# Loading x for two chunks at a time by 4 KB rows, with six table gathers ahead of each load

## The chip, the cores and the metric

The kernel runs on one core of one Trainium2 chip. The time is the device time of one execution in microseconds (us): 480.72 us as the median of three runs (479.46 to 482.99).

The core has five engines that run side by side and meet only at semaphores: TensorE (PE in the rows, with PEld for its weight loads), VectorE (DVE), ScalarE (ACT), GpSimd (POOL) and SyncE (SP). Transfers are issued from the queues of SP, ACT and POOL and are moved by 16 DMA engines that all queues share.

## The reference

A batch of B = 512 samples has 39 ids each; every id picks a row of 16 floats from its table. The 39 rows of a sample go through two layers of pairwise products and a small network:

```python
e = jnp.stack([tbl_0[ids[:, 0]], ..., tbl_38[ids[:, 38]]], axis=1)
z0 = jnp.einsum('bid,bjd->bdij', x0, x0).reshape(B, D, F0 * F0)
cur0 = jax.nn.relu(jnp.einsum('bdk,kl->bld', z0, W0))
next_h, direct0 = jnp.split(cur0, 2, axis=1)
z1 = jnp.einsum('bid,bjd->bdij', x0, next_h).reshape(B, D, F0 * Fk)
cur1 = jax.nn.relu(jnp.einsum('bdk,kl->bld', z1, W1))
result = jnp.concatenate([direct0, cur1], axis=1)
z = jnp.sum(result, axis=-1)
h = jnp.concatenate([z, dense_ctx], axis=1)
h = jnp.maximum(h @ W_top1 + b_top1, 0.0)
h = jnp.maximum(h @ W_top2 + b_top2, 0.0)
y = h @ W_top3
```

Here x0 is e, F0 = 39 fields, D = 16, and each layer has 128 outputs of which 64 of the first layer (next_h, Fk = 64) feed the second.

## The kernel before

The batch is cut into CH = 16 chunks of 32 samples. A chunk is a matrix of 39 rows (the fields) by NC = 512 columns (32 samples times 16), in float32. Each chunk passes these stages:

- **Gather.** POOL issues ten indirect transfers (`gather`, line 187). Each fetches 128 table rows of 64 bytes into `e`, which has two slots (chunk number modulo 2).
- **Store.** When all ten have landed, SP issues five transfers (lines 167 and 172) that write the chunk from `e` to a DRAM matrix `x_rows[c]` of 2 KB rows, one row per field.
- **Load by index.** POOL issues five indirect transfers (`load_x`, line 197), one for each of the POS = 5 positions. Each reads 128 rows of 2 KB, picked by a fixed list, so that each of the 128 partitions holds the five fields it needs. Their target `x` has XS = 3 slots; a slot is used again once the last product of the chunk three before is done (line 195).
- **Layer 0.** VectorE multiplies pairs of positions (`product0`, lines 378, 384, 386) in U0 = 4 units, TensorE contracts them with `w0_sum` (line 227: 7 products of 128 x 512, 14 records in the trace).
- **h.** ScalarE applies relu (line 324) and issues four transfers that spread the 64 rows of h over the partitions (line 331).
- **Layer 1.** VectorE multiplies x by h in U1 = 10 units (`product1`, line 395) and TensorE contracts each (line 239, 40 records). The products lie in a ring of RING = 4 units, so VectorE is at most four units ahead of TensorE.

The sums over the 16 columns are taken by VectorE (lines 402 and 408). A network of three layers ends the program: its first 480 columns are computed between the last units of the last chunk, and 32 columns at the very end.

The order of the units is written out by hand: of chunk c, units 0 to 2 of layer 1 come first (L0_AT = 3), then the four units of layer 0 of chunk c+1, then units 3 to 9 of layer 1 of chunk c. So x of chunk c+1 is first needed by VectorE's line 378 after the third layer 1 unit of chunk c.

POOL's order is a loop over the chunks: load x of chunk c, then the last six gathers of chunk c+1, then the first AHEAD = 4 gathers of chunk c+2 (lines 211 to 216). SP serves the chunks in order, each behind a wait for that chunk's ten gathers.

## Time and profile before

| what | value |
|---|---|
| median of three runs | 480.72 us (479.46 to 482.99) |
| the profiled execution's own time | 483.52 us |
| its span in the trace | 481.4 us |
| TensorE busy | 410.8 us (85%), 936 records |
| VectorE busy | 291.8 us (61%) |
| GpSimd busy | 296.4 us (62%) |
| mean granted TensorE clock | 0.957 of full |
| mean busy share of the DMA queue of POOL's transfers | 17.2% |

The span is from the first to the last instruction. A row of a timeline gives start, duration, engine, line, operation, the tiles written and read, and in brackets how long the engine was idle just before it and what ended that wait. A GpSimd transfer is shown for the time in which GpSimd prepares it; its landing is a later event. A granted clock of 1.00 is 2.4 GHz and 0.50 is 1.2 GHz; a share between them is a mean over a stretch.

### The profile page before, as it was taken

To read this page: it belongs to the slowest core of one execution; us is meant where nothing else is said; L and a number is where in the kernel's file an instruction comes from. 1 tells how busy PE (TensorE), PEld (TensorE's weight loads), DVE (VectorE), ACT (ScalarE), POOL (GpSimd) and SP (SyncE) were. 2 spreads that over 40 slices of the span, in tenths; PEclk is the share of its full clock that TensorE was granted. 3 is DMA by queue.
4 is the path that set the end of the run, shared out by engine and by line. 5 is a ranking of instruction groups with operands and counts; after the bars stand their busy time and mean duration, and the time that the engine had idled before them with its cause. 6 is when DMAs were issued, how large, how long until landed. Compare 5 with 4: busy or idle time off the path is not lost.

```text
span 481.4 us, 2826 instructions
## 1 busy us (share of the span) xinstructions
PE 410.8 (85%) x936; PEld 179.5 (37%) x936; DVE 291.8 (61%) x275; ACT 26.6 (6%) x47; POOL 296.4 (62%) x246
## 2 busy tenths in 40 slices
PE   0042896998989899979999898999798999989997
PEld 0021342443434343434444343434343434334444
DVE  1042583849577576847784957768484859388410
ACT  1000000000000000000000000000000000000112
POOL 5775786758785757867785777577776756300000
PEclk9996998899989899998999998999999999989999
DMA  8135353253525353542624352635453353414000
GB/s 281 17 112 98 112 95 114 40 142 52 127 63 99 112 98 110 95 116 30 179 40 127 65 122 71 117 91 100 111 96 112 58 151 55 113 46 81 1 0 0
DMA packets 26960, 43.92 MB, mean 91 GB/s; under 512 B 7825, under 2 KB 13025, under 8 KB 26818
## 3 DMA queue, kind: packets, MB, share of 16 engines
q10 hardware_dynamic: 10896, 18.77, 20.6%
q0 software_dynamic: 11520, 22.30, 17.2%
q1 hardware_dynamic: 4530, 2.68, 1.9%
q8 instruction: 7, 0.11, 0.1%
q14 instruction: 7, 0.06, 0.0%
HBM read 25.66 MB, written 1.28 MB: 56 GB/s over the span
## 4 chain that ended last, share of the span: by engine, by line
POOL 41%; DMA 22%; issue 15%; PE 11%; SPq 9%; DVE 0%; POOLq 0%; ACT 0%; DVEq 0%
POOL e L187 24%; POOL x L197 17%; DMA x_rows<-e 11%; DMA e<-table,rows_sb 10%; PE acc L239 6%; SPq L167 6%; SPq L172 3%; PE acc L260 2%; PE acc L227 2%; PE h_ps L250 2%; DMA x<-x_rows,index_sb 1%; DMA starts_sb<-table_starts 0%; PE acc L269 0%; DVE prod L378 0%; POOLq L73 0%
## 5 line engine op out<-in xcount | busy, mean ns | idle before, releaser
L239 PE MATMUL acc<-prod,w_sb 128*128 128x512 f32 x640 | 279.9, 596 | 8.5 <-DVE prod L395 8.5
L187 POOL DMA_INDIRECT e<-table,rows_sb x160 | 209.7, 1311 | 48.7 <-issue 48.2
L395 DVE TENSOR_TENSOR prod<-x,h 128x1024 f32<-128x1024 f32 x160 | 192.6, 1223 | 56.0 <-PE acc L239 26.7
L239 PEld LDWEIGHTS acc<-prod,w_sb 128*128 128x128 f32 x640 | 122.2, 191 | 163.3 <-issue 162.3
L227 PE MATMUL acc<-prod,w_sum 128*128 128x512 f32 x224 | 115.3, 673 | 59.4 <-DVE prod L378 59.4
L197 POOL DMA_INDIRECT x<-x_rows,index_sb x80 | 85.8, 1072 | 73.1 <-DMA x_rows<-e 53.6
L378 DVE TENSOR_TENSOR prod<-x 128x1024 f32<-128x1024 f32 x48 | 56.9, 1227 | 102.9 <-DMA x<-x_rows,index_sb 102.9
L227 PEld LDWEIGHTS acc<-prod,w_sum 128*128 128x128 f32 x224 | 47.0, 216 | 126.8 <-issue 118.0
L324 ACT ACTIVATE h_direct<-acc 128x512 f32<-128x512 f32 x16 | 9.6, 597 | 245.7 <-PE acc L227 245.7
L408 DVE TENSOR_REDUCE zin_b<-cur 128x32 f32<-128x512 f32 x16 | 10.9, 679 | 14.6 <-ACT cur L338 14.6
L338 ACT ACTIVATE cur<-acc 128x512 f32<-128x512 f32 x16 | 9.6, 597 | 172.6 <-PE acc L239 172.6
L402 DVE TENSOR_REDUCE zin_a<-h_direct 64x32 f32<-64x512 f32 x16 | 10.9, 683 | 0.5
L386 DVE TENSOR_TENSOR prod<-x 64x512 f32<-64x512 f32 x16 | 11.0, 689 | 0.2
L384 DVE TENSOR_TENSOR prod<-x 64x512 f32<-64x512 f32 x16 | 10.8, 676 | 0.0
L260 PE MATMUL acc<-h_sb,wt_sb 128*128 128x480 f32 (+1 forms) x32 | 8.6, 421 | 0.0
L415 DVE TENSOR_TENSOR w_sum<-w_ij,w_ji 128x896 f32<-128x896 f32 x1 | 1.1, 1092 | 9.0 <-DMA w_ji<-w0b 9.0
L260 PEld LDWEIGHTS acc<-h_sb,wt_sb 128*128 128x128 f32 x32 | 4.9, 191 | 3.5 <-issue 3.5
L250 PE MATMUL h_ps<-zin_b,wt_b 128*128 128x480 f32 (+1 forms) x16 | 4.5, 422 | 0.6 <-DVE zin_b L408 0.6
L250 PE MATMUL h_ps<-zin_a,wt_a 128*128 128x480 f32 (+1 forms) x16 | 4.4, 416 | 0.0
L345 ACT ACTIVATE h_sb<-h_ps,b_sb 128x480 f32<-128x480 f32 (+1 forms) x8 | 3.6, 474 | 13.7 <-PE h_ps L250 13.3
L250 PEld LDWEIGHTS h_ps<-zin_a,wt_a 128*128 128x128 f32 x16 | 2.6, 191 | 2.2 <-issue 2.2
L250 PEld LDWEIGHTS h_ps<-zin_b,wt_b 128*128 128x128 f32 x16 | 2.5, 190 | 2.4 <-issue 1.7
(12 smaller groups left out, 8.5 us busy)
## 6 DMA issues: line engine op xcount, KB each, us to landing
h<-h_direct ACTq DMA_DIRECT2D x64, 256.0 KB, 5.9
e<-table,rows_sb POOLq DMA_INDIRECT x160
w_sb<-w SPq DMA_DIRECT2D x1, 1280.0 KB, 9.0
x<-x_rows,index_sb POOLq DMA_INDIRECT x80, 3.6
x_rows<-e SPq DMA_DIRECT2D x48, 24.4 KB
wt_sb<-wt ACTq DMA_DIRECT2D x1, 512.0 KB, 8.3
x_rows<-e SPq DMA_DIRECT2D x32, 2.5 KB
w_ij<-w0a ACTq DMA_DIRECT2D x1, 448.0 KB, 3.8
```

Of the source, the lines that this page charges most:

```text
L167: sp.dma_start(x_rows[c][0:F, first:first + GATHERS * D], e[r * F:(r + 1) * F, c % 2, :]).then_inc(x_stored[c % 2], 16)
L172: sp.dma_start(x_rows[c][:, first:first + D].rearrange("(j k) d -> j k d", k=TAIL_F), e[TAIL_P:TAIL_END, c % 2, at:at + TAIL_F * D].rearra ...
L187: pool.indirect_dma_start(out=e[:, c % 2, k * D:(k + 1) * D], out_offset=None, in_=table, in_offset=bass.IndirectOffsetOnAxis(ap=rows_sb[: ...
L197: pool.indirect_dma_start(out=x[:, c % XS, a, :], out_offset=None, in_=x_rows[c][0:F, :], in_offset=bass.IndirectOffsetOnAxis(ap=index_sb[ ...
L227: ins = nc.tensor.matmul(acc0[c % 2][:, :], w0_sum[:, t, :], prod[:, u % RING, n, :], start=(t == 0), stop=(t == TILES0 - 1))
L239: ins = nc.tensor.matmul(acc1[c % 2][:, :], w1_sb[:, t, :], prod[:, u % RING, n, :], start=(t == 0), stop=(t == TILES1 - 1))
L250: ins = nc.tensor.matmul(h1_ps[m][:, lo:hi], w[:, cols], z[:, lo:hi], start=(half == 0), stop=(half == 1))
L260: ins = nc.tensor.matmul(h2_ps[m][:, lo:hi], wt2_sb[:, k, m * P:(m + 1) * P], h1_sb[:, k, lo:hi], start=(k == 0), stop=(k == M1 - 1))
L378: nc.vector.tensor_tensor(prod[:, u % RING, :, :], x[:, c % XS, own, :].unsqueeze(1).broadcast_to([P, 2, NC]), others, ALU.mult).then_inc( ...
L386: nc.vector.tensor_tensor(prod[HALF:P, u % RING, 0, :], x[HALF:P, c % XS, 0, :], rest[HALF:P, :], ALU.mult).then_inc(prod_ready, 1)
L395: nc.vector.tensor_tensor(prod[:, u % RING, :, :], x[:, c % XS, a, :].unsqueeze(1).broadcast_to([P, 2, NC]), h[:, c % 2, 2 * q:2 * q + 2, ...
L402: nc.vector.tensor_reduce(zin_a[NF1:P, c * SB:(c + 1) * SB], h_direct[NF1:P, c % 2, :].rearrange("p (b d) -> p b d", d=D), AX_X, ALU.add). ...
```

## The change

From chunk 2 on, chunks 2m and 2m+1 are written side by side into one DRAM matrix `x_pair[m]` with rows of 4 KB, and one load by index (`load_pair`, five transfers of 128 rows of 4 KB) brings both. It is issued once both chunks are stored and, from the pair m = 2 on, once the last product of the pair two before is done. `x` has two slots of a pair each instead of three of a chunk. Chunks 0 and 1 are still loaded one by one, into the two halves of slot 0; chunk 1 has semaphores of its own (`x1_in`). AHEAD goes from 4 to 6: six gathers of the chunk after next stand ahead of a load and four behind it. What VectorE and TensorE compute, and in which order, stays.

```diff
--- before.py
+++ after.py
@@ -58,9 +58,10 @@
 TILES0 = 2 * U0 - 1
 TILES1 = POS * HB
 L0_AT = 3
-AHEAD = 4
+AHEAD = 6
 RING = 4
-XS = 3
+XS = 2
+PC = 2 * NC
 H1, H2 = 512, 256
 M1, M2 = H1 // P, H2 // P
 DENSE = 16
@@ -96,8 +97,11 @@
         b2_sb = sb("b2_sb", [P, M2])
 
         e = sb("e", [P, 2, GATHERS * D])
-        x_rows = [nc.dram_tensor(f"x_rows{c}", [FR, NC], F32, kind="Internal").ap() for c in range(CH)]
-        x = sb("x", [P, XS, POS, NC])
+
+        x_rows = [nc.dram_tensor(f"x_rows{c}", [FR, NC], F32, kind="Internal").ap() for c in range(2)]
+        x_pair = [None] + [nc.dram_tensor(f"x_pair{m}", [FR, PC], F32, kind="Internal").ap()
+                           for m in range(1, CH // 2)]
+        x = sb("x", [P, XS, POS, PC])
         h_direct = sb("h_direct", [P, 2, NC])
         h = sb("h", [P, 2, HB, NC])
         prod = sb("prod", [P, RING, 2, NC])
@@ -124,6 +128,7 @@
         gathered = [sem(f"gathered{s}") for s in range(2)]
         x_stored = [sem(f"x_stored{s}") for s in range(2)]
         x_in = [[sem(f"x_in{s}_{a}") for a in range(POS)] for s in range(XS)]
+        x1_in = [sem(f"x1_in{a}") for a in range(POS)]
         h_in = [[sem(f"h_in{s}_{q}") for q in range(HB // 2)] for s in range(2)]
         w0_ready = sem("w0_ready")
         prod_ready = sem("prod_ready")
@@ -150,6 +155,10 @@
         def unit1(c, k):
             return U0 + c * (U0 + U1) + k + (U0 if k >= L0_AT and c + 1 < CH else 0)
 
+        def x_at(c):
+            m, first = c // 2, c % 2 * NC
+            return x[:, m % XS, :, first:first + NC]
+
         GATHERED = 16 * GATHERS
         X_STORED = 16 * (PARTS + 2)
         H_IN = 16 * 2
@@ -162,15 +171,16 @@
             sp.dma_start(w1_sb[:, :, :], w1).then_inc(w1_in, 16)
             for c in range(CH):
                 sp.wait_ge(gathered[c % 2], GATHERED * (c // 2 + 1))
+                rows = x_rows[c] if c < 2 else x_pair[c // 2][:, c % 2 * NC:(c % 2 + 1) * NC]
                 for r in range(PARTS):
                     first = r * GATHERS * D
-                    sp.dma_start(x_rows[c][0:F, first:first + GATHERS * D],
+                    sp.dma_start(rows[0:F, first:first + GATHERS * D],
                                  e[r * F:(r + 1) * F, c % 2, :]).then_inc(x_stored[c % 2], 16)
                 for n in range(2):
                     first = (PARTS * GATHERS + n) * D
                     at = n * TAIL_F * D
                     sp.dma_start(
-                        x_rows[c][:, first:first + D].rearrange("(j k) d -> j k d", k=TAIL_F),
+                        rows[:, first:first + D].rearrange("(j k) d -> j k d", k=TAIL_F),
                         e[TAIL_P:TAIL_END, c % 2, at:at + TAIL_F * D].rearrange("j (k d) -> j k d", d=D),
                     ).then_inc(x_stored[c % 2], 16)
             sp.wait_ge(y_ready, len(COLS))
@@ -190,14 +200,23 @@
                     ).then_inc(gathered[c % 2], 16)
 
             def load_x(c):
-                pool.wait_ge(x_stored[c % 2], X_STORED * (c // 2 + 1))
-                if c >= XS:
-                    pool.wait_ge(prod_ready, unit1(c - XS, U1 - 1) + 1)
+                pool.wait_ge(x_stored[c], X_STORED)
                 for a in range(POS):
                     pool.indirect_dma_start(
-                        out=x[:, c % XS, a, :], out_offset=None, in_=x_rows[c][0:F, :],
+                        out=x_at(c)[:, a, :], out_offset=None, in_=x_rows[c][0:F, :],
                         in_offset=bass.IndirectOffsetOnAxis(ap=index_sb[:, a:a + 1], axis=0),
-                    ).then_inc(x_in[c % XS][a], 16)
+                    ).then_inc(x1_in[a] if c else x_in[0][a], 16)
+
+            def load_pair(m):
+                for n in range(2):
+                    pool.wait_ge(x_stored[n], X_STORED * (m + 1))
+                if m >= XS:
+                    pool.wait_ge(prod_ready, unit1(2 * (m - XS) + 1, U1 - 1) + 1)
+                for a in range(POS):
+                    pool.indirect_dma_start(
+                        out=x[:, m % XS, a, :], out_offset=None, in_=x_pair[m][0:F, :],
+                        in_offset=bass.IndirectOffsetOnAxis(ap=index_sb[:, a:a + 1], axis=0),
+                    ).then_inc(x_in[m % XS][a], 16)
 
             pool.wait_ge(ids_in, 32)
             for n, cols in enumerate((slice(0, GATHERS), slice(GATHERS, CH * GATHERS))):
@@ -209,7 +228,10 @@
             pool.wait_ge(index_in, 16)
             gather(1, 0, AHEAD)
             for c in range(CH):
-                load_x(c)
+                if c < 2:
+                    load_x(c)
+                elif c % 2:
+                    load_pair(c // 2)
                 if c + 1 < CH:
                     gather(c + 1, AHEAD, GATHERS)
                 if c + 2 < CH:
@@ -368,22 +390,27 @@
                     dve.wait_ge(contracted, u - RING + 1)
 
             def product0(c, k):
-                for a in ((0, 1, 2), (3,), (), (REST,))[k]:
-                    dve.wait_ge(x_in[c % XS][a], 16 * (c // XS + 1))
+                if c < 2 or c % 2 == 0:
+                    for a in ((0, 1, 2), (3,), (), (REST,))[k]:
+                        if c == 1:
+                            dve.wait_ge(x1_in[a], 16)
+                        else:
+                            m = c // 2
+                            dve.wait_ge(x_in[m % XS][a], 16 * (m // XS + 1))
                 u = unit0(c, k)
                 room(u)
                 if k < U0 - 1:
                     (own, first), (_, second) = PAIRS0[k]
-                    others = x[:, c % XS, first:second + 1:second - first, :]
+                    others = x_at(c)[:, first:second + 1:second - first, :]
                     nc.vector.tensor_tensor(
                         prod[:, u % RING, :, :],
-                        x[:, c % XS, own, :].unsqueeze(1).broadcast_to([P, 2, NC]), others,
+                        x_at(c)[:, own, :].unsqueeze(1).broadcast_to([P, 2, NC]), others,
                         ALU.mult).then_inc(prod_ready, 1)
                 else:
-                    rest = x[:, c % XS, REST, :]
+                    rest = x_at(c)[:, REST, :]
                     nc.vector.tensor_tensor(prod[0:HALF, u % RING, 0, :], rest[0:HALF, :],
                                             rest[0:HALF, :], ALU.mult)
-                    nc.vector.tensor_tensor(prod[HALF:P, u % RING, 0, :], x[HALF:P, c % XS, 0, :],
+                    nc.vector.tensor_tensor(prod[HALF:P, u % RING, 0, :], x_at(c)[HALF:P, 0, :],
                                             rest[HALF:P, :], ALU.mult).then_inc(prod_ready, 1)
 
             def product1(c, k):
@@ -394,7 +421,7 @@
                 room(u)
                 nc.vector.tensor_tensor(
                     prod[:, u % RING, :, :],
-                    x[:, c % XS, a, :].unsqueeze(1).broadcast_to([P, 2, NC]),
+                    x_at(c)[:, a, :].unsqueeze(1).broadcast_to([P, 2, NC]),
                     h[:, c % 2, 2 * q:2 * q + 2, :], ALU.mult).then_inc(prod_ready, 1)
 
             def sum_direct(c):
```

On POOL the order of the instructions moves. This is POOL's list of the kernel before, from the first gathers of chunk 1 to the load of chunk 1. `e<-table` is a gather, `x<-x_rows` one of the five transfers of a load:

```order
L187 DMA e<-table,rows_sb 128x16 [waits index_in,rows_ready]
L187 DMA e<-table,rows_sb 128x16 x3
L197 DMA x<-x_rows,index_sb 128x512 [waits x_stored0]
L197 DMA x<-x_rows,index_sb 128x512 x4
L187 DMA e<-table,rows_sb 128x16 x6
L187 DMA e<-table,rows_sb 128x16 [waits x_stored0]
L187 DMA e<-table,rows_sb 128x16 x3
L197 DMA x<-x_rows,index_sb 128x512 [waits x_stored1]
```

And this is the same place after the change:

```order
L197 DMA e<-table,rows_sb 128x16 [waits index_in,rows_ready]
L197 DMA e<-table,rows_sb 128x16 x5
L205 DMA x<-x_rows,index_sb 128x512 [waits x_stored0]
L205 DMA x<-x_rows,index_sb 128x512 x4
L197 DMA e<-table,rows_sb 128x16 x4
L197 DMA e<-table,rows_sb 128x16 [waits x_stored0]
L197 DMA e<-table,rows_sb 128x16 x5
L205 DMA x<-x_rows,index_sb 128x512 [waits x_stored1]
```

Six gathers of chunk 1 now stand ahead of the load of chunk 0 where there were four, and four follow it where there were six.

The second place is the steady part. Before, POOL went from the load of chunk 3 (the first with a wait on the products) to that of chunk 4 in this way:

```order
L197 DMA x<-x_rows,index_sb 128x512 [waits prod_ready,x_stored1]
L197 DMA x<-x_rows,index_sb 128x512 x4
L187 DMA e<-table,rows_sb 128x16 x6
L187 DMA e<-table,rows_sb 128x16 [waits x_stored1]
L187 DMA e<-table,rows_sb 128x16 x3
L197 DMA x<-x_rows,index_sb 128x512 [waits prod_ready,x_stored0]
```

After, from the load of the first pair (chunks 2 and 3) to that of the second pair (chunks 4 and 5):

```order
L216 DMA x<-x_pair,index_sb 128x1024 x4
L197 DMA e<-table,rows_sb 128x16 x4
L197 DMA e<-table,rows_sb 128x16 [waits x_stored1]
L197 DMA e<-table,rows_sb 128x16 x9
L197 DMA e<-table,rows_sb 128x16 [waits x_stored0]
L197 DMA e<-table,rows_sb 128x16 x5
L216 DMA x<-x_pair,index_sb 128x1024 [waits prod_ready,x_stored1,x_stored0]
```

Twenty gathers now stand between two loads, where ten stood, and each load serves two chunks. Between chunk 1's load and the first pair's stand the same twenty rows (four gathers of chunk 2, ten of chunk 3 and six of chunk 4), and the first pair's load waits only for the stores.

## Rows read from the trace of the kernel before

**Rows 1.** The page: span, busy shares, and the chain that ended last.

```profile
span 481.4 us, 2826 instructions
...
PE 410.8 (85%) x936; PEld 179.5 (37%) x936; DVE 291.8 (61%) x275; ACT 26.6 (6%) x47; POOL 296.4 (62%) x246
...
POOL 41%; DMA 22%; issue 15%; PE 11%; SPq 9%; DVE 0%; POOLq 0%; ACT 0%; DVEq 0%
```

**Rows 2.** Waits: engine, line, releaser, us in total, times, longest.

```profile
DVE prod L378 <- DMA x<-x_rows,index_sb: 102.9, 18, 16.8
...
POOL x L197 <- DMA x_rows<-e: 53.6, 16, 9.1
```

**Rows 3.** Timeline of TensorE: start, us, work, idle time before it.

```profile
46.54 7.33 PE L239 MATMUL acc<-prod,w_sb 128*128 128x512 f32 x12 [8.53 <-DVE prod L395]
55.52 6.28 PE L227 MATMUL acc<-prod,w_sum 128*128 128x512 f32 x14 [1.65 <-DVE prod L378]
...
82.71 8.87 PE L227 MATMUL acc<-prod,w_sum 128*128 128x512 f32 x14 [3.75 <-DVE prod L378]
...
224.15 17.33 PE L239 MATMUL acc<-prod,w_sb 128*128 128x512 f32 x40
241.32 6.17 PE L227 MATMUL acc<-prod,w_sum 128*128 128x512 f32 x14
247.33 17.33 PE L239 MATMUL acc<-prod,w_sb 128*128 128x512 f32 x40
...
430.57 20.76 PE L239 MATMUL acc<-prod,w_sb 128*128 128x512 f32 x48
```

**Rows 4.** Timeline of GpSimd, first 110 us.

```profile
22.48 0.94 POOL L197 DMA_INDIRECT x<-x_rows,index_sb  x1 [0.36 <-DMA x_rows<-e]
...
36.04 0.94 POOL L187 DMA_INDIRECT e<-table,rows_sb  x1 [0.30 <-issue]
...
46.58 1.77 POOL L197 DMA_INDIRECT x<-x_rows,index_sb  x1 [4.61 <-DMA x_rows<-e]
...
54.38 1.90 POOL L187 DMA_INDIRECT e<-table,rows_sb  x1 [0.30 <-issue]
...
74.91 0.94 POOL L197 DMA_INDIRECT x<-x_rows,index_sb  x1 [2.46 <-DMA x_rows<-e]
...
77.41 0.95 POOL L197 DMA_INDIRECT x<-x_rows,index_sb  x1 [0.30 <-issue]
...
88.85 0.94 POOL L187 DMA_INDIRECT e<-table,rows_sb  x1 [0.30 <-issue]
...
100.35 1.90 POOL L197 DMA_INDIRECT x<-x_rows,index_sb  x1 [4.97 <-DMA x_rows<-e]
```

**Rows 5.** Timeline of VectorE: layer 0 products of chunks 0 and 2.

```profile
28.81 3.55 DVE L378 TENSOR_TENSOR prod<-x 128x1024 f32<-128x1024 f32 x3 [16.77 <-DMA x<-x_rows,index_sb]
...
81.34 3.49 DVE L378 TENSOR_TENSOR prod<-x 128x1024 f32<-128x1024 f32 x3 [7.73 <-DMA x<-x_rows,index_sb]
```

**Rows 6.** Lines of GpSimd: busy us, mean ns, idle before.

```profile
L187 POOL DMA_INDIRECT e<-table,rows_sb x160 | 209.7, 1311 | 48.7 <-issue 48.2 <-POOL rows_sb L204 0.6
L197 POOL DMA_INDIRECT x<-x_rows,index_sb x80 | 85.8, 1072 | 73.1 <-DMA x_rows<-e 53.6 <-issue 19.5
```

**Rows 7.** Stretches: length, busy us by engine, granted clock, DMA share, GB/s.

```profile
core 0: us, PE busy (x) PEld busy (x) DVE busy (x) ACT busy (x) POOL busy (x), PEclk, DMA share, GB/s
82.71:91.42 8.71, 8.71 (x15) 3.71 (x15) 7.04 (x8) 0.00 (x0) 6.88 (x7) 0.70 0.08 10
...
54.38:72.76 18.38, 17.25 (x40) 7.71 (x41) 16.45 (x16) 0.60 (x1) 15.33 (x10) 1.00 0.43 84
```

**Rows 8.** DMA: POOL's queue, issues with KB and median us to landing.

```profile
q0 software_dynamic: 11520, 22.30, 17.2%
...
h<-h_direct ACTq DMA_DIRECT2D x64, 256.0 KB, 5.9
...
x<-x_rows,index_sb POOLq DMA_INDIRECT x80, 3.6
```


## Prediction

> **What bounds the kernel now.** I read the page first. TensorE is busy for 85% of the span, yet the chain of work that ended last runs through GpSimd for 41% and through transfers for 22%, and through TensorE for only 11% [rows 1]. The table of waits says what that means: VectorE waited 102.9 us for x to land, and GpSimd waited 53.6 us at the load for the stores of the chunk [rows 2]. TensorE's timeline shows the cost. Once, x came in time: there 40 layer 1 records and 14 layer 0 records follow each other without a gap from 224.15 to 247.33, so TensorE needs 17.17 + 6.01 = 23.18 us a chunk [rows 3]. But the first 40-record run after chunk 2's layer 0 starts at 91.42 (the end of the first stretch of [rows 7]) and that after chunk 15's at 430.57 [rows 3]: 339.15 / 13 = 26.1 us a chunk. GpSimd's loop is the slower one: ten gathers at 1.31 us and five loads at 1.07 us, each with 0.30 us of issue behind it, are 16.1 + 6.9 = 23.0 us [rows 4, 6], and the wait for the stores adds 53.6 / 16 = 3.35 us [rows 2]. That makes 26.3 us, the pace that is seen. So TensorE is the next bound, 2.9 us a chunk below this one.
>
> Part of the 26.1 us is clock. After 3.75 us idle the 14 records at 82.71 took 8.71 us to the next run instead of 6.01, at a mean granted clock of 0.70 [rows 3, 7]. It goes away with the gap that causes it.
>
> **AHEAD 4 to 6.** From the start of a chunk's last gather to the start of its load it is 46.58 - 36.04 = 10.5 us to 100.35 - 88.85 = 11.5 us [rows 4]: landing, five stores by SP, their landing. Six gathers and the last one's own turn are 7 x 1.61 = 11.3 us, so this wait is nearly covered; four covered 8.1 us. The price is at the start: two more gathers stand ahead of chunk 0's load, with VectorE idle at 1.25 us each (0.95 + 0.30, rows 4), so that load moves from 22.48 to about 24.9 and layer 0 of chunk 0 from 28.81 [rows 5] to 31.2. Chunk 1's last gather stays near 36.0 (five loads from 24.9 to 31.2, three gathers more), so its load stays at 46.6. TensorE's first layer 1 run moves from 46.54 to 49.0, lasts 7.3 us and ends at 56.3, where chunk 1's layer 0 stood at 55.5 [rows 3]: 0.8 us late.
>
> **One load for two chunks.** In the steady state a pair needs 20 gathers and 5 loads instead of 20 and 10. The trace has no 4 KB row, so the loads are bounded. GpSimd's time for a gather of 64-byte rows and for a load of 2 KB rows is the same 0.94 us with VectorE idle [rows 4], so bytes seem not to count: 0.94 us is the lower bound and twice that, 1.88 us, the upper. I take the lower, since 32 times the bytes changed nothing. A pair is then 20 x 1.61 + 5 x 1.37 = 39.1 us against 46.4 us of TensorE. VectorE will be denser, though, and GpSimd is slower beside it: ten gathers took 18.38 us while VectorE was busy for 16.45 of them [rows 7], 1.84 us each. By that row the pair is 25 x 1.84 = 46.0 us, still under 46.4. At TensorE's pace VectorE would be busy for about 291.8 / 16 = 18.2 of 23.2 us, 79% against 90% in that stretch, so I expect near 41 us and TensorE as the bound.
>
> **What the pair costs.** Chunk 2 must now wait for chunk 3. After chunk 1's load, ten gathers run from 54.38 to 72.76 as before [rows 4, 7]; then come the last four of chunk 3 (72.8 to 78.2, VectorE soon idle) and six of chunk 4 (to 85.7). Chunk 3's last gather starts at 76.9, its stores are in 10.5 us later, at 87.4, and there the first pair's load starts, where chunk 2's stood at 74.91 [rows 4]. The third transfer goes out at 89.9 and before it took 81.34 - 77.41 = 3.9 us from there to VectorE's product [rows 4, 5]. For 4 KB rows I add the transfer: the queue's 17.2% of 481.4 us over 80 loads is at most 1.03 us each [rows 1, 8], so the doubling costs from 0.6 (most of that share taken by other work) to 2.7 us (three transfers at 2.07 us against a pitch of 1.25: 1.6 us of backlog and 1.03). I take 1.2. VectorE starts at 95.0, TensorE 1.4 us later (82.71 - 81.34), at 96.4: 13.7 us later than now.
>
> The Trainium skill, "DMA: Bandwidth & Descriptors", section "Anatomy of one DMA", gives a GpSimd transfer 2.0 us and its bytes at 436 GB/s, which would be 2.6 us for 256 KB where this trace has a median of 3.6, and 0.6 us more for 512 KB; by it the sum would be 0.6 us shorter.
>
> **Is the second pair in time?** The first load ends at 93.7, twenty gathers at 1.61 to 1.84 us end at 126 to 131, and the chunk 5 stores are in at about the same time. With three transfers and the landing x is there by 133 to 139. VectorE wants it for layer 0 of chunk 4 at about 144. From then on the load is released by the last product of the pair two before, which is a chunk and three units (28 us) ahead of need, against some 9 us for the load. The waiting load holds back the twenty gathers behind it, but they have 46.4 us for 39 to 46 us of work, and the pair after next is all that needs them. SP's stores keep their order.
>
> **The sum.** Layer 0 of chunk 2 starts at 96.4, takes 8.7 us (the clock drops in the longer gap) and the 40-record run starts at 105.1. Thirteen chunks at 23.18 are 301.3 us: 406.4. From 430.57 to the end it is 50.8 us now [rows 1, 3], with TensorE hardly waiting: 457.2 us of span against 481.4, so 24.2 us less (339.15 - 301.3 = 37.8 gained, 13.7 paid). The profiled execution took 483.52 us, 2.8 above the median. Taken off it is 459.3, taken off the median 456.5. I predict 457.
>
> **The rivals.**
> 1. GpSimd stays the bound, a little faster. A transfer of 4 KB rows takes it 1.88 us, the upper bound, and all gathers stand at 1.84 with their gap, so a pair takes 20 x 1.84 + 5 x 2.18 = 47.7 us. For: GpSimd prepares every row, and it was at 1.84 beside a dense VectorE. Against: bytes did not count from 64 to 2048. Time: 105.1 + 6 x 47.7 + 23.2 + 50.8 = 465 us of span.
> 2. The burst hurts. Five transfers of 512 KB in 8 us meet the four transfers of h, which take 5.9 us to land now [rows 8]. TensorE does seven units (12 us) between the end of layer 0 and the first use of h, so about 5 us of cover. If h comes 7 us late once a pair, TensorE loses 2 us, and if x's landing adds the backlog of 2.7 us at the first pair, the span is 457.2 + 7 x 2 + 1.5 = 473 us. Against: in the steady state the load starts about when the transfers of h have landed.
> 3. Slower than before: each GpSimd transfer waits out a VectorE product. At 1.90 + 0.30 us [rows 4] for all 25, a pair takes 55 us and the span is 105.1 + 6 x 55 + 23.2 + 50.8 = 509 us. It decides from 50.4 us a pair, 2.0 us a transfer. For: 0.94 us beside an idle VectorE and 1.84 with its gap beside a busy one. Against: the mean of all 160 gathers is 1.31, and TensorE's waits leave VectorE idle for a fifth. The Trainium skill, "SBUF — State Buffer", section "SBUF: two separate sides", has VectorE in some modes lock GpSimd out of a shared port so that it cannot write a transfer's descriptors until the instruction ends. By that rule a denser VectorE slows every gather; the trace agrees in direction, with 0.94 against 1.54 us.
> 4. The steady gain comes but the pair's start costs all of it: it would need 38 us at the first pair, against 13.7 worked out, or a second pair that is late by 24. That is no change.
>
> **Chances.** The forecast 0.76, rival 1 0.10, rival 2 0.08, rival 3 0.03, rival 4 0.03. The likeliest case alone runs from 452 (first pair's load at 85.7, 0.6 us for the bytes, a clock that returns earlier) to 463 (a second pair 5 us late). To leave out no more than 2 in 10 the range reaches to 469, which takes in rivals 1 and part of 2. One per cent, 4.8 us, is about what a measurement of this kernel can tell from no change. Faster by over 1%: 0.92, within 1%: 0.05, slower: 0.03.
>
> **What the changed profile would show.** The wait of VectorE's layer 0 for x falls from 102.9 us to about 45: 19 ahead of chunk 0 (16.8 now and the 2.4 of the two gathers), some 5 ahead of chunk 1 and 20 ahead of chunk 2. TensorE's 40-record runs after chunk 2 start every 23.2 us with a granted clock of 1.00. GpSimd's loads of 4 KB rows take 0.95 us beside an idle VectorE, and its idle time moves to the wait for products. The chain that ended last is TensorE from about 96 us on. I am wrong if layer 0 of chunk 4 or 6 waits for x, if gathers cost 2 us each with their gap, if TensorE waits for h, or if the first pair's products start far from 95.

## The result and the profile after

The changed kernel takes 455.0 us (median of four runs, 453.06 to 455.72) against 481.37 us for the kernel before beside it: a ratio of 0.9447, with a 95% interval from 0.940 to 0.9495. Predicted were 457 us, with a range from 452 to 469. The profiled execution took 455.36 us, with a span of 453.2.

The page of the changed kernel, with the same lines as [rows 1]: span, busy shares, chain that ended last by engine.

```profile
span 453.2 us, 2757 instructions
...
PE 398.2 (88%) x936; PEld 177.6 (39%) x936; DVE 295.5 (65%) x275; ACT 26.6 (6%) x47; POOL 259.6 (57%) x211
...
PE 79%; POOL 14%; issue 4%; DMA 2%; DVE 0%; ACT 0%; DVEq 0%
```

TensorE now makes up 79% of the chain, where GpSimd and the transfers made up 63%.

TensorE's timeline (start, duration, work, idle time before it), to be set beside [rows 3]. L261 is layer 1, L249 layer 0.

```profile
61.87 17.33 PE L261 MATMUL acc<-prod,w_sb 128*128 128x512 f32 x40
91.12 9.23 PE L249 MATMUL acc<-prod,w_sum 128*128 128x512 f32 x14 [11.93 <-DVE prod L405]
100.18 17.33 PE L261 MATMUL acc<-prod,w_sb 128*128 128x512 f32 x40
117.35 6.17 PE L249 MATMUL acc<-prod,w_sum 128*128 128x512 f32 x14
123.36 17.33 PE L261 MATMUL acc<-prod,w_sb 128*128 128x512 f32 x40
...
401.46 20.76 PE L261 MATMUL acc<-prod,w_sb 128*128 128x512 f32 x48
```

From 100.18 to 401.46 thirteen chunks pass in 301.28 us, 23.18 us each; before it was 339.15 us, 26.1 each. No row after 91.12 has an idle time until the small network at the end, and each chunk is 40 + 14 records back to back.

The waits of the same kernel (engine, line, releaser, us in total, times, longest), for [rows 2].

```profile
POOL x L216 <- DVE prod L422: 23.8, 3, 14.5
DVE prod L422 <- DMA h<-h_direct: 21.8, 12, 11.4
DVE prod L405 <- DMA x<-x_rows,index_sb: 20.9, 2, 19.3
DVE prod L405 <- DMA x<-x_pair,index_sb: 16.2, 2, 15.9
```

VectorE waits 37.1 us for x instead of 102.9, in four waits, all ahead of chunks 0, 1 and 2: 19.3 us, 1.5 us and 16.2 us. GpSimd's wait for the stores (53.6 us before) is gone from the loads; a wait for the last product of an older pair stands there now, at three of the seven pair loads.

GpSimd's timeline up to the first pair's load (L216), beside [rows 4].

```profile
35.59 0.99 POOL L197 DMA_INDIRECT e<-table,rows_sb  x1 [0.30 <-issue]
...
44.36 0.95 POOL L205 DMA_INDIRECT x<-x_rows,index_sb  x1 [0.30 <-issue]
...
50.77 1.55 POOL L197 DMA_INDIRECT e<-table,rows_sb  x1 [0.30 <-issue]
...
71.35 1.34 POOL L197 DMA_INDIRECT e<-table,rows_sb  x1 [0.30 <-issue]
...
81.21 0.94 POOL L216 DMA_INDIRECT x<-x_pair,index_sb  x1 [0.30 <-issue]
...
83.70 0.93 POOL L216 DMA_INDIRECT x<-x_pair,index_sb  x1 [0.30 <-issue]
```

And VectorE's two waits that matter, for x of chunk 2 and for h of chunk 3:

```profile
89.75 1.23 DVE L405 TENSOR_TENSOR prod<-x 128x1024 f32<-128x1024 f32 x1 [15.90 <-DMA x<-x_pair,index_sb]
...
133.71 2.36 DVE L422 TENSOR_TENSOR prod<-x,h 128x1024 f32<-128x1024 f32 x2 [3.77 <-DMA h<-h_direct]
```

### The profile page after: what moved, and what is told of

Read it like the earlier page. It is cut to its first block, busy times and chain, and to the rows that moved or that the text cites. A ratio compares the mean times of both kernels' runs of the same rounds, so it can differ in the third digit from the quotient of the medians.

```text
span 453.2 us, 2757 instructions
## 1 busy us (share of the span) xinstructions
PE 398.2 (88%) x936; PEld 177.6 (39%) x936; DVE 295.5 (65%) x275; ACT 26.6 (6%) x47; POOL 259.6 (57%) x211
## 4 chain that ended last, share of the span: by engine, by line
PE 79%; POOL 14%; issue 4%; DMA 2%; DVE 0%; ACT 0%; DVEq 0%
PE acc L261 56%; PE acc L249 19%; POOL e L197 11%; POOL x L205 2%; PE acc L282 2%; PE h_ps L272 2%; DMA x<-x_pair,index_sb 1%; DMA starts_sb<-table_starts 1%; PE acc L291 0%; POOL x L216 0%; DVE prod L405 0%; POOL rows_sb L223 0%; DVE zin_b L435 0%; ACT cur L360 0%; ACT h_sb L371 0%
## 5 line engine op out<-in xcount | busy, mean ns | idle before, releaser
L261 PE MATMUL acc<-prod,w_sb 128*128 128x512 f32 x640 | 280.0, 596 | 8.3 <-DVE prod L422 8.3
L197 POOL DMA_INDIRECT e<-table,rows_sb x160 | 201.7, 1261 | 48.7 <-issue 47.9
L261 PEld LDWEIGHTS acc<-prod,w_sb 128*128 128x128 f32 x640 | 122.2, 191 | 163.2 <-issue 163.1
L249 PE MATMUL acc<-prod,w_sum 128*128 128x512 f32 x224 | 103.5, 615 | 44.3 <-DVE prod L405 44.3
L405 DVE TENSOR_TENSOR prod<-x 128x1024 f32<-128x1024 f32 x48 | 58.2, 1224 | 51.6 <-DMA x<-x_rows,index_sb 20.9
L249 PEld LDWEIGHTS acc<-prod,w_sum 128*128 128x128 f32 x224 | 44.1, 198 | 100.6 <-issue 99.3
L216 POOL DMA_INDIRECT x<-x_pair,index_sb x35 | 47.4, 1354 | 33.5 <-DVE prod L422 23.8
L205 POOL DMA_INDIRECT x<-x_rows,index_sb x10 | 9.6, 962 | 3.0 <-issue 3.0
L367 ACT ACTIVATE h_sb<-h_ps,b_sb 128x480 f32<-128x480 f32 (+1 forms) x8 | 3.6, 474 | 13.7 <-PE h_ps L272 13.3
(13 smaller groups left out, 11.3 us busy)
```

The costliest lines, as they stand in the source:

```text
L197: pool.indirect_dma_start(out=e[:, c % 2, k * D:(k + 1) * D], out_offset=None, in_=table, in_offset=bass.IndirectOffsetOnAxis(ap=rows_sb[: ...
L205: pool.indirect_dma_start(out=x_at(c)[:, a, :], out_offset=None, in_=x_rows[c][0:F, :], in_offset=bass.IndirectOffsetOnAxis(ap=index_sb[:, ...
L216: pool.indirect_dma_start(out=x[:, m % XS, a, :], out_offset=None, in_=x_pair[m][0:F, :], in_offset=bass.IndirectOffsetOnAxis(ap=index_sb[ ...
L249: ins = nc.tensor.matmul(acc0[c % 2][:, :], w0_sum[:, t, :], prod[:, u % RING, n, :], start=(t == 0), stop=(t == TILES0 - 1))
L261: ins = nc.tensor.matmul(acc1[c % 2][:, :], w1_sb[:, t, :], prod[:, u % RING, n, :], start=(t == 0), stop=(t == TILES1 - 1))
L405: nc.vector.tensor_tensor(prod[:, u % RING, :, :], x_at(c)[:, own, :].unsqueeze(1).broadcast_to([P, 2, NC]), others, ALU.mult).then_inc(pr ...
```

## Experiments

The times are medians; every run stands beside runs of the kernel before on the same chip, and the ratio is to those. The last three columns are read from the trace of one execution of each.

| kernel | us | ratio (95% interval) | 40-record run after chunk 2's layer 0 starts at | to the run after chunk 15's | per chunk |
|---|---|---|---|---|---|
| before | 481.37 | 1 | 91.42 | 339.15 | 26.1 |
| changed | 455.0 | 0.945 (0.940 to 0.950) | 100.18 | 301.28 | 23.18 |
| AHEAD 6 alone | 454.83 | 0.941 (0.934 to 0.948) | 86.69 | 315.51 | 24.3 |
| pairs, AHEAD 4 | 457.25 | 0.951 (0.943 to 0.959) | 101.54 | 301.27 | 23.18 |
| pairs from chunk 4 | 455.75 | 0.947 (0.941 to 0.953) | 86.11 | 315.88 | 24.3 |
| pair by ten transfers | 466.22 | 0.968 (0.962 to 0.973) | 100.99 | 310.22 | 23.9 |

The 24.3 us in two rows are not of one kind: with AHEAD 6 alone the time is lost a little at a time, while with pairs from chunk 4 every chunk takes 23.18 us but for one gap, whose cost the mean spreads over thirteen.

### AHEAD 6 alone

```diff
 (the kernel before)
-AHEAD = 4
+AHEAD = 6
```

> The kernel before with one number changed, AHEAD from 4 to 6; x is still loaded chunk by chunk with 2 KB rows in three slots. My theory (GpSimd's loop sets the pace as long as it is longer than TensorE's 23.18 us, and a load covered by seven gathers no longer waits for the stores): gathers at 1.26 + 0.30 us and loads at 1.35 + 0.30 us, as they stand in the trace after the change, make a loop of 15.6 + 8.3 = 23.9 us, 0.7 above TensorE. Chunk 2 isn't held up by chunk 3, so its 40-record run starts near 85 instead of 100, and the drift of 0.7 us over 13 chunks costs up to 9 us: 437 to 447 us, faster than the whole change. Rival (the pair loads are what brings the gain, since the ten loads of a pair keep GpSimd behind): the pace stays at 25 us or more a chunk and the time is 465 us or more. Second rival: the wait for the stores comes back because the stores land later under load: 450 to 460 us, with a wait of 1 to 2 us ahead of each load.

Measured: 454.83 us. This is the largest finding of the study: one number brings the whole gain, with chunk-by-chunk loads and 2 KB rows. But it isn't the 437 to 447 us that I expected. TensorE's timeline of this kernel:

```profile
63.51 17.33 PE L239 MATMUL acc<-prod,w_sb 128*128 128x512 f32 x40
...
86.69 17.33 PE L239 MATMUL acc<-prod,w_sb 128*128 128x512 f32 x40
...
156.21 17.33 PE L239 MATMUL acc<-prod,w_sb 128*128 128x512 f32 x40
174.33 6.25 PE L227 MATMUL acc<-prod,w_sum 128*128 128x512 f32 x14 [0.79 <-DVE prod L378]
180.41 17.33 PE L239 MATMUL acc<-prod,w_sb 128*128 128x512 f32 x40
199.97 6.25 PE L227 MATMUL acc<-prod,w_sum 128*128 128x512 f32 x14 [2.23 <-DVE prod L378]
...
402.20 20.76 PE L239 MATMUL acc<-prod,w_sb 128*128 128x512 f32 x48
```

Chunk 2 isn't held up (86.69 where the change has 100.18), and four chunks run at 23.18 us. Then idle times of 0.8 to 2.3 us stand ahead of eight of the last ten layer 0 runs: GpSimd has fallen behind. Its loop over five chunks, from one load to the load five later, in a table of stretches (length, busy us and count by engine, granted clock, DMA share, GB/s), and then the gathers (L187) and the loads (L197) of the same stretch alone:

```profile
core 0: us, PE busy (x) PEld busy (x) DVE busy (x) ACT busy (x) POOL busy (x), PEclk, DMA share, GB/s
165.73:291.19 125.46, 118.68 (x275) 51.58 (x274) 91.19 (x88) 5.97 (x10) 102.60 (x75) 1.00 0.47 101
```

```profile
165.73:291.19 125.46, 74.22 (x50) 1.00 0.47 101
```

```profile
165.73:291.19 125.46, 28.38 (x25) 1.00 0.47 101
```

The loop is 125.46 / 5 = 25.1 us. A gather took 74.22 / 50 = 1.48 us and a load 28.38 / 25 = 1.14 us, each with 0.30 us of issue: 10 x 1.78 + 5 x 1.44 = 25.0. So neither rival holds. The time lies in the second rival's range of 450 to 460 us, but not for its reason: GpSimd waited for the stores once in this kernel, for 10 us ahead of the last load, when nothing was left to do. The loop is longer than my 23.9 us because I took the turns from the changed kernel, where gathers were 1.26 us on the mean, and TensorE sets the pace there. Here GpSimd sets it: its loads fall mostly into VectorE's wait for x, its gathers beside the products.

### The pairs with AHEAD 4

```diff
 (the changed kernel)
-AHEAD = 6
+AHEAD = 4
```

> The changed kernel with AHEAD put back to 4. My theory: a pair load then waits 2 us for the stores (9.9 us from the last gather's start, five turns of 1.56 cover 7.8), so GpSimd needs about 42 us a pair, still under TensorE's 46.4; the steady runs keep 23.2 us a chunk and only the start moves. 451 to 457 us. Rival (six gathers ahead carry much of the gain): GpSimd falls behind, TensorE waits for x at every pair, 460 us or more.

Measured: 457.25 us, 0.25 us above the range that I gave. The pace after the start is as expected:

```profile
29.86 9.31 PE L249 MATMUL acc<-prod,w_sum 128*128 128x512 f32 x14 [29.86 <-DVE prod L405]
...
93.48 8.22 PE L249 MATMUL acc<-prod,w_sum 128*128 128x512 f32 x14 [14.53 <-DVE prod L405]
```

Chunk 0 starts 2.5 us earlier than in the changed kernel (29.86 against 32.34), chunk 2 2.4 us later (93.48 against 91.12), and from there on the pace is 23.18 us. The wait for the stores is not as I told it, 2 us at each load: GpSimd was idle for 1.5 us ahead of the first pair's load, for 4.5 us ahead of the fourth's and for 0.5 us or less ahead of the second's and the third's, and the last three waited for products. Behind the first pair TensorE has no idle time. With pairs, six gathers ahead bring chunk 2's 40-record run 1.4 us forward (100.18 against 101.54); the medians differ by 2.3 us, but their intervals overlap, so that these runs don't tell it from nothing. So the two parts of the change are two remedies for the same trouble, and either brings nearly all of the gain: 5.9% by AHEAD alone, 4.9% by the pairs alone, 5.5% by both.

### Pairs from chunk 4 on

```diff
 (the changed kernel)
+FIRST = 4
...
-                rows = x_rows[c] if c < 2 else x_pair[c // 2][:, c % 2 * NC:(c % 2 + 1) * NC]
+                rows = x_rows[c] if c < FIRST else x_pair[c // 2][:, c % 2 * NC:(c % 2 + 1) * NC]
...
-                if c < 2:
+                if c < FIRST:
                     load_x(c)
```

> The changed kernel with chunks 2 and 3 also loaded one by one with 2 KB rows (into the two halves of slot 1); pairs begin with chunks 4 and 5. My theory: the 11.9 us that TensorE waits ahead of chunk 2 are not a fault of the start but the price of the step from single loads to pairs, ten more gathers that stand ahead of the first pair. The wait moves to chunk 4 and is about as long: TensorE idle 10 to 15 us there, 451 to 457 us in all. Rival (the start itself is what costs, because GpSimd is behind after the first chunks and catches up later): no wait of over 3 us at chunk 4 and 440 to 446 us.

Measured: 455.75 us, and the wait is where my theory puts it. Here 139.29 is layer 0 of chunk 4; a run of 40 records stands just ahead of it.

```profile
109.28 17.33 PE L262 MATMUL acc<-prod,w_sb 128*128 128x512 f32 x40
139.29 7.93 PE L250 MATMUL acc<-prod,w_sum 128*128 128x512 f32 x14 [12.68 <-DVE prod L406]
147.06 17.33 PE L262 MATMUL acc<-prod,w_sb 128*128 128x512 f32 x40
```

TensorE is idle for 12.68 us at chunk 4 and not at chunk 2. The gap is the price of going from single loads to pairs, wherever that is done: ten more gathers stand ahead of the first pair.

### The pair by ten transfers of 2 KB rows

```diff
 (the changed kernel, load_pair)
-                    pool.indirect_dma_start(
-                        out=x[:, m % XS, a, :], out_offset=None, in_=x_pair[m][0:F, :],
+                    for n in range(2):
+                        pool.indirect_dma_start(
+                            out=x[:, m % XS, a, n * NC:(n + 1) * NC], out_offset=None,
+                            in_=x_half[2 * m + n][0:F, :],
```

> The changed kernel with its order and its waits, but each pair is brought by ten transfers with 2 KB rows (two matrices a pair) instead of five with 4 KB rows. So it undoes the merging alone. My theory: what merging saves is GpSimd's turns. 20 x 1.56 + 10 x 1.6 = 47.2 us a pair against TensorE's 46.4: GpSimd becomes the bound again by some 0.8 us a pair, and the first pair's products start about 1.5 us later. 455 to 461 us. Rival (GpSimd's turns are not what counts once the loads stand well ahead): within 1 us of the changed kernel. Second rival (GpSimd's turn grows with the bytes): the transfers of 2 KB rows are shorter than those of 4 KB rows, and it is as fast or faster.

Measured: 466.22 us, 5 us above the range that I gave, in the direction of my theory. GpSimd's timeline: the first of ten loads, the first of the twenty gathers behind them, and the first load of the next pair.

```profile
176.55 1.41 POOL L217 DMA_INDIRECT x<-x_half,index_sb  x1 [0.30 <-issue]
...
191.64 1.88 POOL L197 DMA_INDIRECT e<-table,rows_sb  x1 [0.30 <-issue]
...
224.59 1.41 POOL L217 DMA_INDIRECT x<-x_half,index_sb  x1 [0.31 <-issue]
```

A pair takes 224.59 - 176.55 = 48.0 us, 15.1 for the ten loads and 32.95 for the twenty gathers (1.65 a turn, where I had put 1.56). That is 1.7 us over TensorE's 46.35, and TensorE's thirteen chunks took 310.2 us, 8.9 more, which is nearly all of the 10.1 us between the two spans (463.3 and 453.2). So merging saves GpSimd five turns a pair, and in this order of the loads that decides. Set beside AHEAD 6 alone, which has the same transfers in another order and takes 454.83 us, the order of the pairs without the merging costs 11 us.

### How much room GpSimd has

```diff
 (the changed kernel, end of gather)
+                if c >= 1 and end == GATHERS:
+                    for k in range(EXTRA):
+                        if c >= 2:
+                            pool.wait_ge(spare_in[k], 16 * (c - 1))
+                        pool.indirect_dma_start(
+                            out=spare[:, k, :], out_offset=None, in_=table,
```

> The changed kernel with two more table gathers after each chunk's ten (chunks 1 to 15), into a tile that nothing reads: four more turns of GpSimd a pair. My theory (GpSimd has 46.4 - 40 = 6.4 us to spare a pair once the pairs run): 4 x 1.6 us just fit. Only the start pays, since six of them stand ahead of the first pair's load: 8 to 9 us, and at most 0.5 us a pair after it. 462 to 467 us. Rival (there is no slack, GpSimd or the queue of its transfers is close to its limit all the way): 6.4 us a pair more, 500 us.

> The same with four more gathers a chunk, eight a pair. My theory: 40 + 12.8 = 52.8 us a pair, GpSimd is the bound again by 6.4 us a pair, so TensorE's 40-record runs come in pairs with a gap of about 6 us between pairs. 17 us at the start and six times 6.4 us: 505 to 515 us. Rival (slack is larger than the row of idle time says): under 490 us.

Measured: 465.4 us with two more gathers a chunk and 503.9 us with four (two timed runs each; the first is in the range that I gave, the second 1.1 us under it). TensorE's timeline of the first, layer 0 of chunk 2 and the only later row with an idle time:

```profile
101.52 8.97 PE L260 MATMUL acc<-prod,w_sum 128*128 128x512 f32 x14 [22.55 <-DVE prod L416]
...
336.57 6.25 PE L260 MATMUL acc<-prod,w_sum 128*128 128x512 f32 x14 [0.29 <-DVE prod L416]
```

And of the second, layer 0 of chunks 2, 4 and 6:

```profile
108.77 9.13 PE L260 MATMUL acc<-prod,w_sum 128*128 128x512 f32 x14 [27.27 <-DVE prod L416]
...
161.43 7.94 PE L260 MATMUL acc<-prod,w_sum 128*128 128x512 f32 x14 [3.19 <-DVE prod L416]
...
214.09 7.68 PE L260 MATMUL acc<-prod,w_sum 128*128 128x512 f32 x14 [4.37 <-DVE prod L416]
```

Four more turns a pair fit: chunk 2 comes 10.4 us later (101.52 against 91.12) and that is all. Eight don't, and TensorE waits 3 to 5 us at each of the next five pairs, with the clock's loss on top (7.94 and 7.68 us, at a mean granted clock of 0.78 and 0.81, for records that take 6.17 at 1.00). The room in a pair is between four and eight turns.

### VectorE's products made small

```diff
 (AHEAD 6 alone)
+            nc.vector.memset(prod[:, :, :, :], 0.0).then_inc(zeroed, 1)
...
-                    prod[:, u % RING, :, :],
-                    x[:, c % XS, a, :].unsqueeze(1).broadcast_to([P, 2, NC]),
-                    h[:, c % 2, 2 * q:2 * q + 2, :], ALU.mult)
+                    prod[:, u % RING, :, 0:SMALL],
+                    x[:, c % XS, a, 0:SMALL].unsqueeze(1).broadcast_to([P, 2, SMALL]),
+                    h[:, c % 2, 2 * q:2 * q + 2, 0:SMALL], ALU.mult)
```

> The kernel before with AHEAD 6 (chunk by chunk, 2 KB rows) and VectorE's products cut to 16 of 512 columns; the rest of the products' ring is set to zero once at the start. TensorE, GpSimd and all transfers have the same work as in the run with AHEAD 6 alone. My theory (GpSimd's turn is stretched by the VectorE instruction that runs beside it): every gather and load takes 0.95 us, the loop is 15 x 1.25 = 18.8 us, TensorE is never kept waiting after chunk 1 and its 40-record runs start every 23.2 us: 436 to 441 us. Rival (the stretch is from the transfers in flight or from GpSimd's own rings): the turns stay near 1.3 us, the loop near 24 us, and the time within 3 us of the run with AHEAD 6 alone.

This kernel leaves out 496 of the 512 columns of every product and so doesn't compute the reference; it is there for its time alone. Measured: 438.74 us, ratio 0.907 (0.899 to 0.916). The lines of GpSimd (busy us, mean ns, idle time before), L188 the gathers and L198 the loads:

```profile
L188 POOL DMA_INDIRECT e<-table,rows_sb x160 | 151.8, 949 | 48.7 <-issue 47.9 <-POOL rows_sb L205 0.6 <-DVE prod L397 0.3
L198 POOL DMA_INDIRECT x<-x_rows,index_sb x80 | 75.6, 945 | 71.4 <-DVE prod L397 42.1 <-issue 20.4 <-DMA x_rows<-e 8.9
```

The means are down to 0.949 us for the gathers and 0.945 us for the loads, from 1.327 and 1.195 in the same kernel with full products. The transfers, their bytes and their rows are the same. So it is VectorE's work beside GpSimd that stretches the turns. Of the 16.6 us between the spans of this kernel and of AHEAD 6 alone (436.4 and 453.0), 14.2 are that kernel's drift (315.51 us for thirteen chunks against 301.27) and 2.4 its later start (86.69 against 84.30). TensorE's runs start every 23.18 us from chunk 1 to the end here, so behind chunk 1 no order of the loads can bring more.

How VectorE stretches a turn can be read from the records. These four are from the changed kernel, two products of VectorE and two transfers of GpSimd:

```profile
119.27 1.23 DVE L422 TENSOR_TENSOR prod<-x,h 128x1024 f32<-128x1024 f32 x1 [0.33 <-PE acc L249]
119.43 1.88 POOL L216 DMA_INDIRECT x<-x_pair,index_sb  x1 [0.30 <-issue]
...
121.01 1.21 DVE L422 TENSOR_TENSOR prod<-x,h 128x1024 f32<-128x1024 f32 x1
...
121.61 1.42 POOL L216 DMA_INDIRECT x<-x_pair,index_sb  x1 [0.30 <-issue]
```

The products end at 120.50 and 122.22, the transfers at 121.31 and 123.03: 0.81 us later both times, however long they took. This holds for nearly all that are stretched. With AHEAD 6 alone 133 of the 240 transfers took over 1.0 us, and 132 of them ended 0.81 to 0.83 us after the end of a VectorE product; in the kernel before it is 105 of 106, in the changed kernel 119 of 124. None ended so after one of VectorE's sums over columns. So GpSimd waits for the end of the product that is running and then needs 0.82 us more. That engines meet only at semaphores, as I wrote of the chip, is too strong: these two meet here without one.

### Layer 0 of chunks 2 and 3 behind chunk 1

```diff
 (the changed kernel, for VectorE and TensorE)
-L0_AT = 3
+L0_AT = [3] * CH
+L0_AT[1:3] = U1, 0
...
-                for k in range(U1):
-                    if k == L0_AT and c + 1 < CH:
+                for k in range(U1 + 1):
+                    if k == L0_AT[c] and c + 1 < CH:
```

> The changed kernel with layer 0 of chunks 2 and 3 moved behind all ten layer 1 units of chunk 1, on VectorE and TensorE (it stood behind the third unit of chunk 1 and the third of chunk 2); all else as it was. My theory: the wait for the first pair stays where it is in time, but the seven units that wait behind it for nothing run first and fill 12 us of it. What is left is a wait of 1 to 4 us for h of chunk 2 and perhaps 2 to 4 us at chunk 4, whose pair now comes just in time. 442 to 448 us. Rival (GpSimd is what bounds the stretch up to the second pair, so the gap only moves to chunk 4): 452 us or more, with 10 us idle at chunk 4.

Measured: 450.7 us, between the two, with TensorE's timeline:

```profile
64.04 29.35 PE L262 MATMUL acc<-prod,w_sb 128*128 128x512 f32 x68
94.41 12.49 PE L250 MATMUL acc<-prod,w_sum 128*128 128x512 f32 x28 [1.02 <-DVE prod L408]
109.39 24.25 PE L262 MATMUL acc<-prod,w_sb 128*128 128x512 f32 x52 [2.49 <-DVE prod L425]
```

The gap of 11.93 us of the changed kernel is down to 1.02 us ahead of the pair and 2.49 us for h of chunk 2, and no gap stands at chunk 4, so the rival is out. The median is 2.7 us above my range. In the profiled execution, whose span is 446.7 us, the first long layer 1 run started at 64.04 where the changed kernel had 61.87, and the 52 records from 109.39 took 24.25 us, where 52 at the pace of the long runs (17.33 us for 40) are 22.5.

The last three runs set the versions beside each other on one chip.

> The changed kernel once more, on one chip with the next two, so that the three can be set beside each other. 453 to 457 us.

> The kernel with layer 0 of chunks 2 and 3 behind all of chunk 1, on the same chip. In its trace 6.5 us less of TensorE's idle and slow time stood ahead of chunk 4. My theory: that is a gain of its own, 4 to 7 us under the changed kernel here. Rival: the 4.3 us between the medians are a difference between two chips, and here it is under 2 us.

> The kernel before with AHEAD 6 alone, on the same chip. My theory: GpSimd's drift of 1.1 us a chunk costs as much as the step to pairs, so it is within 2 us of the changed kernel here too. Rival: one of the two is over 4 us faster.

| kernel | us (six runs) | ratio (95% interval) |
|---|---|---|
| changed | 455.73 (454.35 to 456.29) | 0.9457 (0.9411 to 0.9503) |
| layer 0 later | 449.16 (445.94 to 450.50) | 0.9321 (0.9267 to 0.9374) |
| AHEAD 6 alone | 453.02 (450.42 to 455.31) | 0.9397 (0.9347 to 0.9447) |

The changed kernel is in the range that I gave. The reordered kernel is the fastest of all that compute the reference, 6.6 us under the changed one, within the 4 to 7 that I gave. This time its trace does have a gap at chunk 4, of 2.7 us, which I had put at 2 to 4, beside 3.1 us for h of chunk 2: the second pair comes just in time or just late, far from the rival's 10 us. Between the changed kernel and AHEAD 6 alone lie 2.7 us: over the 2 that I gave, under the rival's 4, and their intervals overlap. The whole change is no better than its one-number half.

## Why the prediction was right

**The bound and the pace.** The next bound was TensorE at 23.18 us a chunk, read from the one chunk whose x had come in time [rows 3]. Measured: 23.18 in each of thirteen chunks. That term, 37.8 us of gain, was right to 0.1 us (37.87).

**The wait for the stores.** I gave 10.5 to 11.5 us from the last gather's start to the load and 11.3 us of cover. The changed kernel has no wait at any load up to the second pair: 8.8 us pass from 35.59 to 44.36 and 9.9 us from 71.35 to 81.21, and GpSimd was busy in all of it. So the stores had landed by then, at least 1.6 us sooner than the rows of before said. Of that, 1.1 and 1.4 us lie in SP's issuing of the five stores, which for chunks 1 and 3 took 3.9 and 4.2 us before and 2.8 us both times after; why it is shorter is open.

**The start.** I paid 13.7 us for chunk 2's wait for chunk 3, and it was 8.4 (91.12 against 82.71). This is the term that was furthest off, and it shows one of the signs of being wrong that I had named: the first pair's products start at 89.75, 5 us from 95. VectorE's waits for x are 37.1 us instead of the 45 that I gave: 19.3, 1.5 and 16.2 us for chunks 0, 1 and 2, where I had 19, 5 and 20. The first pair's load came at 81.21, not 87.4: chunk 1's load 2.2 us earlier (44.36 for 46.6), its five transfers in 6.4 us instead of 7.8, the twenty gathers in 30.4 instead of 31.3, and 1.7 us of wait for stores that had landed. Against this, the third transfer took 6.05 us to VectorE's product, where I had 5.1. I had added 1.2 us for the longer rows:

```profile
x<-x_pair,index_sb POOLq DMA_INDIRECT x35, 5.7
```

The median landing of a 512 KB transfer is 5.7 us, that of a 256 KB one was 3.6 [rows 8]: 2.1 us more. The formula of the Trainium skill, "DMA: Bandwidth & Descriptors", section "Anatomy of one DMA", has 0.6 us more for the second 256 KB, and as an estimate 2.6 and 3.2 us in all; the trace doesn't agree, with 3.6 and 5.7. The five transfers of a load go out one behind another, so these landings may hold some of the wait for the one ahead.

**A load of 4 KB rows costs GpSimd no more than one of 2 KB rows.** Right: 0.94 us beside an idle VectorE, as the row at 81.21 shows.

**The pair's length.** I expected near 41 us with 46.0 as the upper case. (The 39.1 us of the recorded sum price a load at 1.37 us, the mean of before; by the 0.94 us that I said I took it is 38.4.) Two pairs, from the load at 119.43 to the one at 200.58:

```profile
core 0: us, PE busy (x) PEld busy (x) DVE busy (x) ACT busy (x) POOL busy (x), PEclk, DMA share, GB/s
119.43:200.58 81.15, 81.15 (x190) 35.91 (x189) 63.90 (x60) 4.18 (x7) 65.92 (x50) 1.00 0.50 121
```

81.15 / 2 = 40.6 us, with VectorE busy for 79% as worked out. The fifty turns have 65.92 / 50 = 1.32 us of busy time and 0.30 of issue. From the fifth pair's load on, GpSimd waits for products:

```profile
246.59 1.82 POOL L216 DMA_INDIRECT x<-x_pair,index_sb  x1 [4.66 <-DVE prod L422]
...
292.94 1.82 POOL L216 DMA_INDIRECT x<-x_pair,index_sb  x1 [4.65 <-DVE prod L422]
```

4.7 us at the loads at 246.59 and 292.94 is the slack of 46.35 less a pair's work; at the last load the wait is 14.5 us, because only fourteen gathers stand ahead of it. The runs with more gathers agree: four turns fit, eight don't.

**Rival 1** (GpSimd stays the bound at 47.7 us a pair) was out for the changed kernel, but the ten transfers show how near it is: 48.0 us a pair with five more turns.

**Rival 2** (the burst delays h) happened at one pair and cost nothing. VectorE waited 3.77 us for h of chunk 3 at 133.71, while the second pair was landing; at the later pairs it waited 1.2 us at most. TensorE has no idle time there; its cover of some 5 us held.

**Rival 3** (each GpSimd transfer waits out a VectorE product) has the right mechanism, but it isn't large enough to decide. The small products show it: with them a gather's 1.33 us of AHEAD 6 alone becomes 0.95. The ends of the stretched transfers, 0.82 us behind the end of a product, show it once more. But not every transfer meets a product: 81 of 205 took 1.0 us or less in the changed kernel. The Trainium skill, "SBUF — State Buffer", section "SBUF: two separate sides", tells of VectorE locking GpSimd out of a shared port; the runs agree with that rule in that GpSimd goes on when the product ends (132 of 133 transfers), and they don't show the port. Over the changed kernel's steady part the turn with its issue is 1.62 us, under the 2.0 from which this rival would have decided.

**Rival 4** (the start costs all of the gain) didn't come: the start cost 8.4 of 38 us.

**The end.** From the last long run to the end it is 51.7 us, 0.9 more than before. The last small matmuls ran at a lower granted clock, 0.76 over the last 9.2 us where the kernel before had 0.95 over its last 9.4. Whether the change has a part in it isn't shown: two traces of AHEAD 6 alone differ as well, with 0.88 and 0.79 over their last 9.2 us.

The sum is 457.2 - 4.9 (start) + 0.9 (end) = 453.2 us, the measured span. What the prediction left out is that AHEAD 6 alone would do: it noted that six gathers nearly cover the wait, but gave this part no time of its own. By its own numbers, 16.1 + 6.9 = 23.0 us a chunk without a wait, GpSimd would have been level with TensorE.

## What to carry to other kernels

When an engine that only issues transfers is the bound by some 10%, first take out its waits and only then its instructions: here six gathers of the next-but-one chunk ahead of each load brought 5.9%, and merging the loads on top of that brought nothing, since its steady gain was paid back by a gap at the step to pairs. Such a step costs what the second half of the first batch needs (12 us here), and work that doesn't depend on it should be moved into that gap: seven units moved there brought 6.6 us more. An engine's time for a turn that was read where another engine sets the pace (1.26 us) may not hold where it sets the pace itself (1.48 us). Cost each part of a change alone in the prediction, even where both cure the same wait.

## What was not expected of the hardware

An indirect transfer takes GpSimd 0.95 us to prepare with VectorE idle, whether its 128 rows are 64 bytes, 2 KB or 4 KB long, and up to 2.00 us beside VectorE's products of 128 x 1024, because it waits for the end of the product that is running. The mean isn't a function of VectorE's busy share alone. With AHEAD 6 alone VectorE was busy for 91.19 of 125.46 us (73%) and a gather took 1.48 us; in the changed kernel, from 119.43 to 200.58, it was busy for 79% and a gather took 1.31 us (52.45 us for forty). What counts is how the products lie. Where TensorE sets the pace, VectorE starts a product about every 1.72 us, and a GpSimd turn that meets one often takes the same 1.72 us (1.42 and 0.30). Where GpSimd sets it, VectorE waits for x and then runs five products in 5.76 us without a break, and turns of 1.96 and 0.30 us stand beside them, while the loads fall into the wait. This fits the rows (loads 1.14, gathers 1.48), but no run changed the spacing alone. Why the granted clock of the last 9 us differs, even between two executions of one kernel (0.70 and 0.86 for the kernel with layer 0 later), is open as well.
